# Finer interleaving of a last batch's stages with the shared expert, and eight row scatters moved ahead of a normalisation

### What does this kernel compute?

```python
def _L0_ffn_ref(x, router_w, router_bias, gate_w, up_w, down_w, sgate_w, sup_w, sdown_w):
    TOPK = 4
    B, T, D = x.shape
    flat = x.reshape(B * T, D)
    logits = flat.astype(jnp.float32) @ router_w.T + router_bias
    scores = jax.nn.softmax(logits, axis=-1)
    topk_scores, topk_idx = jax.lax.top_k(scores, TOPK)
    topk_scores = topk_scores / jnp.clip(topk_scores.sum(axis=-1, keepdims=True), 1e-12, None)
    h = jax.nn.silu(jnp.einsum('nd,ehd->neh', flat, gate_w)) * jnp.einsum('nd,ehd->neh', flat, up_w)
    expert_out = jnp.einsum('neh,edh->ned', h, down_w)
    sel = jnp.take_along_axis(expert_out, topk_idx[:, :, None], axis=1)
    out = (sel * topk_scores.astype(flat.dtype)[:, :, None]).sum(axis=1)
    out = out + jax.nn.silu(flat @ sgate_w.T) * (flat @ sup_w.T) @ sdown_w.T
    return out.reshape(B, T, D)
...
x = x + _L0_xattn_ref(ctx_1024, _layernorm(x, axis=-1), ctx_1024, ...)
x = x + _L0_ffn_ref(_layernorm(x, axis=-1), ...)
```

### What does the change do?

Each shared step is now cut in three places (after the gate product, after the up product, after the down product) where it had two, and the last batch's stages are put at new places among these thirds. TensorE signals the gate product and the up product separately: ScalarE's Silu waits for the gate product alone, VectorE's product waits for the Silu and for the up product. This holds for all 16 shared steps, the closing ones too. On GpSimd eight of the third batch's sixteen scatters are issued before it waits for the last normalisation's statistics.

| stage of the last batch | before, it stands behind | after, it stands behind |
|---|---|---|
| YT | up 0 | up 0 |
| AT, two halves | up 0; up 1 | up 0; gate 1 |
| WC, two halves, then statistics | down 0; up 2 | up 1; down 0 |
| scaling (VectorE) | down 1 | gate 2 |
| XT, two halves | up 3; down 2 | down 1; gate 3 |
| LG; routing | up 4; down 3 | up 3; down 2 |
| counts and RK | up 5 | down 3 |
| bases; tiles | down 4; down 5 | gate 5; gate 6 |

```diff
-LATE_STAGES = {0: ("YT", GROUPS - 1), 1: ("AT", B - 1, 0), 2: ("AT", B - 1, 1), 3: ("WC", B - 1, 0), 4: ("WC", B - 1, 1),
-               6: ("XT", B - 1, 0), 7: ("XT", B - 1, 1), 8: ("LG", B - 1, 0), 10: ("RK", B - 1, 0)}
-LATE_NORM, LATE_SCALING, LATE_ROUTE, LATE_COUNTS, LATE_BASES, LATE_TILES = 4, 5, 9, 10, 11, 13
+LATE_STAGES = {1: ("YT", GROUPS - 1), 2: ("AT", B - 1, 0), 3: ("AT", B - 1, 1), 4: ("WC", B - 1, 0), 5: ("WC", B - 1, 1),
+               8: ("XT", B - 1, 0), 9: ("XT", B - 1, 1), 10: ("LG", B - 1, 0), 14: ("RK", B - 1, 0)}
+LATE_NORM, LATE_SCALING, LATE_ROUTE, LATE_COUNTS, LATE_BASES, LATE_TILES = 5, 6, 11, 14, 15, 18
...
+SCATTERED_BETWEEN = SCATTERED_EARLY + QT * TOPK // 2
...
-            def shared_up(k):
+            def shared_product(w, bank, k):
 
                 b, c = divmod(k, SC)
+                for i in range(C):
+                    mm = pe.matmul(bank[:, :], w[:, i, c * P:(c + 1) * P], xn2T[:, i, b * T:(b + 1) * T],
+                                   start=i == 0, stop=i == C - 1)
+                mm.then_inc(sg_full, 1)
+
+            def shared_gate(k):
+
                 if k >= 2:
                     pe.wait_ge(sg_hid, k - 1)
-                for w, bank in ((sg, s_bank[k % 2]), (su, m_bank[k % 2])):
-                    for i in range(C):
-                        mm = pe.matmul(bank[:, :], w[:, i, c * P:(c + 1) * P], xn2T[:, i, b * T:(b + 1) * T],
-                                       start=i == 0, stop=i == C - 1)
-                mm.then_inc(sg_full, 1)
+                shared_product(sg, s_bank[k % 2], k)
+
+            def shared_up(k):
+
+                shared_gate(k)
+                shared_product(su, m_bank[k % 2], k)
...
             for k in range(SH_BATCHES * SC):
-                shared_up(k)
+                shared_gate(k)
+                beside(3 * k)
+                shared_product(su, m_bank[k % 2], k)
                 if k == 0:
                     pe.wait_ge(o_rdy, GROUPS)
-                beside(2 * k)
+                beside(3 * k + 1)
                 if k:
                     shared_down(k - 1)
-                beside(2 * k + 1)
+                beside(3 * k + 2)
...
             def shared_gate(k):
-                act.wait_ge(sg_full, k + 1)
+                act.wait_ge(sg_full, 2 * k + 1)
...
+            for n in range(SCATTERED_EARLY, SCATTERED_BETWEEN):
+                scatter_tokens(n)
             norm_scaling(2, B - 1)
-            for n in range(SCATTERED_EARLY, NT * TOPK):
+            for n in range(SCATTERED_BETWEEN, NT * TOPK):
                 scatter_tokens(n)
...
             def shared_hidden(k):
                 dve.wait_ge(sg_act, k + 1)
+                dve.wait_ge(sg_full, 2 * k + 2)
...
             for k in range(SH_UPS):
                 if k >= SC and k % SC == 1:
                     shared_sum(k // SC - 1)
+                beside(3 * k)
                 shared_hidden(k)
-                beside(2 * k)
-                beside(2 * k + 1)
+                beside(3 * k + 1)
+                beside(3 * k + 2)
```

More of the change, by code:

```diff
@@ L137 @@
         STAGE_NO[_st] = len(STAGE_NO)
-for _half in sorted(LATE_STAGES):
-    STAGE_NO[LATE_STAGES[_half]] = len(STAGE_NO)
+for _third in sorted(LATE_STAGES):
+    STAGE_NO[LATE_STAGES[_third]] = len(STAGE_NO)
 def through(*stage):
@@ L707, in _, with beside @@
             small = s_bank[2]
-            def beside(half):
-                if half == LATE_COUNTS:
+            def beside(third):
+                if third == LATE_COUNTS:
                     pe.wait_ge(mask_rdy, B)
                     pe.matmul(small[0:E, 0:1], mask[:, B, 0, :], onesb[:, 0:1], start=True, stop=True).then_inc(counts, 1)
-                if half in LATE_STAGES:
-                    stage(*LATE_STAGES[half])
-                if half == LATE_BASES:
+                if third in LATE_STAGES:
+                    stage(*LATE_STAGES[third])
+                if third == LATE_BASES:
                     pe.wait_ge(tiles_rdy, 1)
@@ L720, in beside @@
                     pe.matmul(small[0:1, 128:128 + E], fill_f[:, :], ident[0:E, 0:E], start=True, stop=True).then_inc(bases, 1)
-                if half == LATE_TILES:
+                if third == LATE_TILES:
                     pe.wait_ge(tile_rdy, 1)
@@ L908, in _, with beside @@
                         router_exp(b)
[L910 to L914, removed]
+            def beside(third):
+                if third in LATE_STAGES:
+                    stage(*LATE_STAGES[third])
+                if third == LATE_ROUTE:
                     router_exp(B - 1)
             def shared_gate(k):
-                act.wait_ge(sg_full, k + 1)
+                act.wait_ge(sg_full, 2 * k + 1)
                 if k >= 2:
@@ L1320, in beside @@
                     dve.nop().then_inc(tiles_rdy, 1)
-                if half in LATE_STAGES:
-                    stage(*LATE_STAGES[half])
-                if half == LATE_NORM:
+                if third in LATE_STAGES:
+                    stage(*LATE_STAGES[third])
+                if third == LATE_NORM:
                     for t in range(QT):
                         norm_statistics(2, B - 1, t)
-                if half == LATE_SCALING:
+                if third == LATE_SCALING:
                     norm_scaling(2, B - 1)
-                if LATE_STAGES.get(half) == ("LG", B - 1, 0):
+                if LATE_STAGES.get(third) == ("LG", B - 1, 0):
                     route_sub(B - 1)
-                if half == LATE_ROUTE:
+                if third == LATE_ROUTE:
                     for step in range(ROUTE_STEPS):
                         route(B - 1, step)
-                if LATE_STAGES.get(half) == ("RK", B - 1, 0):
+                if LATE_STAGES.get(third) == ("RK", B - 1, 0):
                     for step in range(PLACE_STEPS):
                         place(B - 1, step)
-                if half == LATE_BASES:
+                if third == LATE_BASES:
                     dve.wait_ge(bases, 1)
```

### What did one profiled run look like?

The page is one execution under the profiler, slowest core; times in us unless marked ns, Lnnn a source line. Parts: engine busy times, 40 slices in busy tenths (PEclk is TensorE's granted clock), DMA queues, the critical chain, the costliest instruction groups (busy, mean ns, idle before and its releaser), DMA issues.

```text
span 586.1 us, 11246 instructions
## 1 busy us (share of the span) xinstructions
PE 518.6 (88%) x2811; PEld 300.6 (51%) x2812; DVE 386.0 (66%) x1231; ACT 310.3 (53%) x642; POOL 273.4 (47%) x370
## 2 busy tenths in 40 slices
PE   3376999998999888989998898989999999999991
PEld 2132223333343233323423555539999999999661
DVE  3567697668968778888774237335666666666278
ACT  2211666675665655646567212126777777778210
POOL 5712650260813372503352047725777778777300
PEclk9767999999999898988999999998999999999996
DMA  6466284036500169101101995874655556555495
GB/s 195 140 204 192 71 198 91 29 93 164 114 2 29 55 198 247 60 1 39 57 13 47 375 433 195 274 223 131 178 171 174 172 167 177 171 174 157 184 371 217
DMA packets 60104, 90.57 MB, mean 155 GB/s; under 512 B 8262, under 2 KB 50854, under 8 KB 59558
## 3 DMA queue, kind: packets, MB, share of 16 engines
q1 hardware_dynamic: 47862, 64.72, 36.8%
q0 software_dynamic: 7680, 21.37, 10.2%
q10 hardware_dynamic: 4528, 4.07, 2.1%
HBM read 55.56 MB, written 34.28 MB: 153 GB/s over the span
## 4 chain that ended last, share of the span: by engine, by line
PE 62%; DVE 15%; DMA 8%; SPq 7%; issue 5%; ACT 2%; POOL 1%; ACTq 0%; DVEq 0%
PE m_bank L794 15%; PE o_bank L701 7%; PE m_bank L687 6%; PE s_bank L675 6%; PE misc L615 4%; DVE mx L1287 4%; PE s_bank L804 4%; PE s_bank L784 4%; PE misc L804 4%; SPq L509 3%; DMA weights<-mturn 3%; PE s_bank L737 2%; PE m_bank L737 2%; SPq L447 2%; PE misc L638 2%
## 5 line engine op out<-in xcount | busy, mean ns | idle before, releaser
L1287 DVE TENSOR_REDUCE mx<-m_bank 128x1 f32<-128x512 f32 x256 | 163.7, 680 | 59.7 <-PE m_bank L687 58.8
L903 ACT ACTIVATE weights<-s_bank 128x512 f32<-128x512 f32 x256 | 141.3, 605 | 99.6 <-PE s_bank L675 99.2
L687 PE MATMUL m_bank<-weights 96*128 96x512 bf16 x256 | 103.4, 409 | 27.7 <-DVE mx L1287 14.6
L1116 POOL DMA_INDIRECT choice_rows<-late,dest_k x96 | 94.1, 980 | 33.5 <-POOL dest_k L1108 22.5
L675 PE MATMUL s_bank<-weights 99*128 99x512 bf16 x256 | 98.8, 393 | 7.6 <-DMA weights<-mturn 5.8
L794 PE MATMUL m_bank<-late,early 128*128 128x128 f32 x768 | 103.0, 278 | 0.1
L794 PEld LDWEIGHTS m_bank<-late,early 128*128 128x128 f32 x768 | 94.9, 194 | 0.4 <-ACT early L934 0.3
L1077 POOL DMA_INDIRECT slot_rows<-xrow,slot_i x64 | 62.4, 975 | 47.5 <-DVEq L1278 27.9
L701 PE MATMUL o_bank<-weights 128*32 128x512 f32 x512 | 71.2, 629 | 0.0
L687 PEld LDWEIGHTS m_bank<-weights 96*128 96x128 bf16 x256 | 29.2, 115 | 77.5 <-DVE mx L1287 47.5
L675 PEld LDWEIGHTS s_bank<-weights 99*128 99x128 bf16 x256 | 26.0, 102 | 68.2 <-ACT weights L903 31.2
(11 more groups left out here) (169 smaller groups left out, 751.9 us busy)
## 6 DMA issues: line engine op xcount, KB each, us to landing
late<-slot_rows SPq DMA_DIRECT2D x96, 134.0 KB
weights<-in_wall SPq DMA_DIRECT2D x4, 3072.0 KB, 21.5
weights<-parts SPq DMA_DIRECT2D x36, 256.0 KB, 5.4
weights<-choice_rows SPq DMA_DIRECT2D x16, 512.0 KB, 5.4
parts<-early SPq DMA_DIRECT2D x16, 384.0 KB, 2.5
slot_rows<-zeros SPq DMA_DIRECT2D x33, 134.0 KB, 3.0
weights<-parts SPq DMA_DIRECT2D x18, 128.0 KB, 2.6
early<-in_ctxT SPq DMA_DIRECT2D x4, 512.0 KB, 5.1
```

The costliest lines, as they stand in the source:

```text
L687: pe.matmul(m_bank[n % M_BANKS][:, :], qs[b % 2][0:SHIFT_ROW, h, t:T:QT], ks[b % 2][0:SHIFT_ROW, h, :], start=True, stop=True).then_inc(m_ ...
L903: act.activation(expo[s % P_RING], s_bank[s % S_BANKS][:, :], ACT.Exp, scale=SCALE).then_inc(exp_done, 1)
L1116: pool.indirect_dma_start(choice_rows, bass.IndirectOffsetOnAxis(ap=dest_k[r][:, 0:1], axis=0), yo[:, r, :], None).then_inc(z_out[r], 16)
L1287: dve.tensor_reduce(mx[:, g % 2, t * GH + j:t * GH + j + 1], m_bank[n % M_BANKS][:, :], AX.X, ALU.max, negate=True).then_inc(m_done, 1)
```

### What were the times without the change?

| | before |
|---|---|
| median of 3 runs | 584.33 us |
| the profiled execution: time, span | 587.87 us, 586.1 us |
| TensorE (PE) busy | 518.6 us, 88% |
| VectorE (DVE) busy | 386.0 us, 66% |
| ScalarE (ACT) busy | 310.3 us, 53% |
| GpSimd (POOL) busy | 273.4 us, 47% |
| granted TensorE clock, mean | 0.951 of full speed |
| DMA | 90.57 MB, mean 155 GB/s |

### Did it help?

Change in run time: -0.76%.

The median is 579.16 us in 17 runs, against 584.7 us in 17 runs of the kernel before on the same chip; the ratio is 0.9924 with a 95% interval of 0.9902 to 0.9947, or 4.4 us of 584.33 (the two medians alone give 0.9905, inside that interval). The profiled execution took 582.37 us with a span of 580.6 us.

A forecast was written before the change was run, and what follows sets the result against it. The prediction took the last batch's routing and zero rows to bound the loop's opening, TensorE's shared work close second. Opening 3.1, closing Silu 0.6 and clock 1.0 sum to 4.7 us, giving 579.6 us, range 576.5 to 583.5.

The forecast's parts named there:

- the zero rows decide the opening: Before the expert loop: zeros land near 386 us, first gathered tile near 389, from fill addresses about 5 us earlier.
- a close second bound: At the loop's opening: TensorE's own shared work, ended at 391.74 us before; nothing is won beyond it.
- these 5 us: VectorE's fill addresses for the last batch: expected at 361.5 us instead of 366.30.
- about 1.7 us of idle time: TensorE's shared work: most of its 1.33 and 0.81 us waits regained, ending near 390.0 us.
- no Silu between TensorE's last shared product and the last hidden product: At the loop's opening: Silu needs only the gate product, so the loop opens near 390.9 us, 3.1 us earlier.
- the scatters end about 6 us earlier: GpSimd ahead of the loop: eight scatters fill part of its 31.57 us of idle.
- The feared case: GpSimd: early scatters queue behind expert weights, everything behind slips some 9 us, about 592 us; 0.05 for over 1% slower.
- the clock probably stay at the upper level: TensorE behind the loop's opening: with under 1 us of idle it probably avoids half speed, worth about 1 us.
- the closing chain drop a Silu of 0.6 us: Closing chain at the kernel's end: one Silu of 0.60 us leaves it.
- The forecast sum of 4.7 us: Whole kernel: 3.1 us from the opening, 0.6 from the closing chain, 1.0 from the clock.

### Why was the prediction right, and where its steps were off?

The time of 579.6 us was forecast, 579.16 was measured, with a ratio of 0.9924 (0.9902 to 0.9947) to the kernel before. The main cause: the expert loop, which runs on gathered tiles of 128 rows, opens 3.65 us earlier (67.86 instead of 71.51 us behind TensorE's first product for the shared expert). The last batch's routing gets its counts sooner, and SyncE gets its 32 fill addresses, where it writes the zero rows that must land ahead of the first gather, 5.3 us sooner (38.49 instead of 43.76 us). It takes two parts of the change together, the finer places of the stages and the Silu that waits for the gate product alone. With the places alone the addresses came 1.7 us sooner and the loop opened at 71.99 us; with the separate signals alone 0.5 us sooner and at 71.17; with both, and only the eight scatters put back, 5.2 us sooner and at 67.93. With the zeros held back and all else as changed the loop opened at 71.93 us and the gain was gone (ratio 0.9981, 0.9945 to 1.0018).

- The prediction had the zero rows decide the opening, with TensorE's own shared work as a close second bound. Right. Before, TensorE waited 2.31 us for a gathered tile behind its last shared product, and the zeros' packets, not the scatters', were the last to move ahead of the gather; now it waits 0.84 us for VectorE's last hidden product (the Silu of a gate product times its up product), with the first gather issued 4.78 us ahead. Of the 3.65 us, 2.18 are TensorE's earlier end and 1.47 the shorter wait behind it. The fill addresses came 5.3 us earlier where about 5 were forecast, but the forecast gave no sum for these 5 us.
- It had TensorE get back about 1.7 us of idle time, from two waits of 1.33 and 0.81 us. A term too small: it got back 4.36 - 2.16 = 2.20 us. Those two waits gave 1.65 us (0.49 us is left of them). Missed was that the earlier Silu also lets VectorE finish the last attention output sooner: the first idle time fell from 1.69 to 1.13 us. With the separate signals alone it was 1.13 us too.
- It had no Silu between TensorE's last shared product and the last hidden product, so that the loop opens about 0.9 us behind TensorE's end. Right: 0.84 us, against 1.41 with the Silu waiting for both products. But this hid what the signal is worth. With stages at their new places, eight scatters put back, and the Silu waiting for both products, the loop opened at 71.99 us; with the Silu waiting for the gate product alone, at 67.93: 4.06 us. The new places put only one product of TensorE between a transpose and the stage that reads its copy, and the copy stands behind a Silu on ScalarE. When that Silu waits for the up product, TensorE idles 1.21 us ahead of the projection and 1.25 us ahead of the router. The prediction took the places as good by themselves; alone they opened the loop no earlier than before.
- It had the scatters end about 6 us earlier, because eight of them fill idle time of GpSimd. The last was issued 6.8 us earlier (57.1 us behind the first shared product to its end, against 63.9), but with the eight put back it was still 4.2 us earlier (59.7), by the earlier normalisation, and the loop opened at 67.93 us. So this part of the change gave the opening nothing in these profiles; with the scatters put back, though, the first tile was ready only about 0.3 us ahead of its use, an estimate from the gather's issue (65.31 us) and the 2.3 us that a tile took to open the loop elsewhere, so there the move may still buy safety. The feared case, scatters held up behind the weights' load, did not come: the eight were issued every 1.27 us from 323.76 to 332.63 us, and the scaling factor began at 339.92 us.
- It had the clock probably stay at the upper level, worth about 1 us. In the profiles the loop took 1.37 us less and the clock stayed at 1.00 of full speed (2.4 GHz) where it had been at 0.50 (1.2 GHz). How much of that the change causes is only partly shown: see the last section.
- It had the closing chain drop a Silu of 0.6 us. Mis-sized: the tail lost 0.23 us in the two profiles. The last hidden product came 0.58 us sooner against the loop's end (24.19 us instead of 24.77), but two sums later VectorE waited for a load of expert results, which then stood at the end of the chain with 6.79 us. Between runs the tail varied from 36.55 to 38.15 us, so the rest of 0.6 can't be resolved.

The forecast sum of 4.7 us stands between the 4.4 us of the ratio and the 3.65 + 1.37 + 0.23 = 5.25 us of the two profiles: opening and clock were under-sized against the profiles by 0.55 and 0.37 us, the tail over-sized by 0.37. That the total came within 0.5 us is partly luck: these misses offset each other in part, and single runs of the changed kernel took 575.44 to 582.55 us.

### What carries over to other kernels?

When stages are set closer together among another job's steps, look at every engine that serves both in program order: the gain of the places came only when the Silu ahead of a copy stopped waiting for a product that it does not read (71.99 against 67.93 us). Signal each product by itself, so that a reader waits for what it reads and no more. And when the bound has a close second, size the gain by the second one: 5.3 us of earlier fill addresses were worth 3.65.

### What did the runs show of the hardware?

- TensorE's clock at the opening of the loop is not a function of the idle time ahead of it alone. It fell to 0.50 of full speed, the lower of its two levels, behind 2.31 and 3.60 us of idle in two profiles of the kernel before and behind 4.91 us with the zeros held back. It stayed at 1.00 behind 2.53 us with the separate signals alone, behind 1.41 with the new places alone, and behind 0.84 with the change. Where it fell the loop took 151.96 to 152.35 us, where it stayed 150.63 to 150.93: 1.0 to 1.7 us. The Trainium skill ("TensorE: Matmul & The Clock Gate", section "Part 1: The HAM clock gate") says that the clock knows two levels and that the window by which it is judged is "free-running", not tied to the kernel's start. By that the same idle time could end on either level; the rows at 2.31 and 2.53 us agree, but no run here shows the window itself. Whether the change would keep the clock up in every execution is therefore likely, not shown.
- The landing of the 32 blocks of zeros and the scatters varies: in the kernel before the first gather followed the last issue of zeros by 3.6 us in one profile and 5.1 us in the other. With the change this variation fell in time in which TensorE still had work, in the profiles taken here.
